# Attention rewritten for a two-layer conditioned transformer: score matmuls in two row halves, maxima six tiles ahead, head centring folded into the weights

**Profiler page.** How to read it: one execution, slowest core, us unless ns; L and a number is a source line. 1 busy time by engine, 2 the same in 40 slices (tenths; PEclk the granted TensorE clock), 3 DMA queues, 4 the chain that set the end, 5 groups by cost and what they waited for, 6 DMA issues and landing times. The chain is left out here.

```text
span 1595.7 us, 20145 instructions
## 1 busy us (share of the span) xinstructions
PE 1338.8 (84%) x7033; PEld 973.8 (61%) x7033; DVE 950.1 (60%) x1900; ACT 629.0 (39%) x1064; POOL 257.7 (16%) x164
## 2 busy tenths in 40 slices
PE   5468788888794899659889898767999999999998
PEld 1335445454342789535455554436889899888897
DVE  3757567676554765556667676536655555555445
ACT  2225455554554332124545555535433222232221
POOL 4405317155010500410001001012000000000000
PEclk9759799899897899769989998987989999999999
DMA  7031130311302200121221302102001011010000
GB/s 245 6 67 23 24 68 1 68 23 23 68 1 72 59 1 1 45 63 27 46 46 24 68 16 52 23 26 79 16 26 34 1 43 33 12 34 1 16 16 30
DMA packets 36274, 60.97 MB, mean 38 GB/s; under 512 B 4611, under 2 KB 19060, under 8 KB 36190
## 3 DMA queue, kind: packets, MB, share of 16 engines
q1 hardware_dynamic: 36190, 59.87, 14.7%
HBM read 28.67 MB, written 2.41 MB: 19 GB/s over the span
## 5 line engine op out<-in xcount | busy, mean ns | idle before, releaser
L841 DVE TENSOR_REDUCE neg_max_a<-ps_max 128x1 f32<-128x512 f32 x512 | 324.8, 683 | 112.6 <-PE ps_max L488 111.7
L674 ACT ACTIVATE probs_a<-ps_ring 128x512 f32<-128x512 f32 x512 | 282.7, 595 | 235.8 <-PE ps_ring L498 230.1
L1628 PE MATMUL ps_h<-XS_m,W_m 128*128 128x512 f32 (+1 forms) x1260 | 320.7, 400 | 4.9 <-DVE W_m L1454 4.9
L1644 PE MATMUL ps_y<-W_m,HHI_m 128*128 128x288 f32 x1440 | 295.8, 299 | 7.3 <-DVE HLO_m L1532 6.2
L498 PE MATMUL ps_ring<-STK 96*128 96x512 f32 x512 | 247.2, 486 | 54.2 <-DMA STK<-neg_max_rows_a 35.6
L1382 ACT ACTIVATE G_m<-ps_h,b1T 128x512 f32<-128x512 f32 x180 | 123.4, 688 | 406.6 <-PE ps_h L1628 404.7
L1628 PEld LDWEIGHTS ps_h<-XS_m,W_m 128*128 128x128 f32 (+1 forms) x1260 | 233.2, 192 | 48.4 <-issue 5.3
L1644 PEld LDWEIGHTS ps_y<-W_m,HHI_m 128*128 128x128 f32 x1440 | 239.4, 191 | 26.3 <-DVE HLO_m L1532 8.7
L488 PE MATMUL ps_max<-STK 96*128 96x512 f32 x512 | 230.6, 459 | 0.8
L498 PEld LDWEIGHTS ps_ring<-STK 96*128 96x128 f32 x512 | 106.0, 208 | 201.2 <-ACT probs_a L674 126.9
L1644 PE MATMUL ps_y<-W_m,HLO_m 128*128 128x288 f32 x720 | 213.6, 297 | 0.0
(11 more groups left out here) (172 smaller groups left out, 1119.9 us busy)
## 6 DMA issues: line engine op xcount, KB each, us to landing
STK<-src_a SPq DMA_DIRECT2D x192, 144.0 KB
raw_m<-in_L_cond_w SPq DMA_DIRECT2D x18, 576.0 KB, 4.0
X<-in_x SPq DMA_DIRECT2D x1, 2304.0 KB, 15.9
gates<-mod_rows SPq DMA_DIRECT2D x4, 576.0 KB, 5.1
out<-X SPq DMA_DIRECT2D x4, 576.0 KB, 3.0
raw_m<-in_L_cond_w SPq DMA_DIRECT2D x14, 144.0 KB, 2.6
wm_s<-in_L_cond_w_mod SPq DMA_DIRECT2D x1, 1728.0 KB
wm_s<-in_L_cond_w_adaln SPq DMA_DIRECT2D x1, 1728.0 KB
```

The costliest lines, as they stand in the source:

```text
L674: act.activation(probs[:, i % 2, j, :], ps_ring[:, n % RING, :], ACT.Exp, scale=SCALE).then_inc(ring_done, 1)
L841: dve.reduce_max(neg_max[:, (n % HG) * TB + n // HG:(n % HG) * TB + n // HG + 1], ps_max[:, n % MAX_RING, :], AX, negate=True).then_inc(ma ...
L1628: mm = pe.matmul(ps_h[:, c % 3, :], W1[e % n_slots][0:r, w, P * c:P * c + P], XS[0:r, x, bass.ds(b * NB, NB)], start=(m == 0), stop=(m == ...
L1644: mm = pe.matmul(ps_y[:, k, 0:C], h[:, c % 3, cols], w2[:, w, c, :], start=(c == 0 and m == 0), stop=(c == NHC - 1 and m == 2))
```

**Old kernel.**

- time, median of 3 runs: 1596.82 us (1596.64 to 1597.25)
- profiled execution: 1597.53 us, span 1595.7 us, mean granted clock 0.905
- setup: from 0 to about 85 us
- attention of layer 0: from about 90 to 490 us
- MLP of layer 0: from about 490 to 645 us
- attention of layer 1: from about 665 to 1010 us
- MLP of layer 1: from about 1010 us to the end

**Computes.**

```python
xn = _ln(x) * (1 + sc_msa[:, None, :]) + sh_msa[:, None, :]
qkv = xn @ w_qkv + b_qkv
q, k, v = split into heads
q = _ln(q, g_q)
k = _ln(k, g_k)
attn = softmax(einsum('bhqd,bhkd->bhqk', q, k) * HD ** (-0.5))
o = einsum('bhqk,bhkd->bhqd', attn, v)  # back to B x N x 288
x = x + g_msa[:, None, :] * (o @ w_proj + b_proj)
xn2 = _ln(x) * (1 + sc_mlp[:, None, :]) + sh_mlp[:, None, :]
h = gelu(xn2 @ w1 + b1)
x = x + g_mlp[:, None, :] * (h @ w2 + b2)
```

**Patch.** The two attentions are written anew. A `Plan` gives every piece of other work a step and a place in it (0 to 3), for all batches, unrolled; maxima run six steps ahead of the exponents. The stack of a head has 55 rows, and two heads of a group sit in rows 0 to 54, two in rows 64 to 118; neighbouring score matmuls take turns between the halves. The exponents have three PSUM banks and the maxima two (before: two and three). `src`, `neg_max` and its rows have two buffers, V three (layer 0) or two, and the attention's output has its own split operand. In layer 0 the head means are taken out of `w_qkv` and `b_qkv` in setup, and both gains go to one product on q; in layer 1 q and k are computed transposed, with their bias on ScalarE's eviction. The modulation moves from VectorE to ScalarE. The value matmuls of a tile come in two halves of 256 columns, at two places. `clear_stacks` only fills ones. The diff, cut to its core (the old loops are in the kernel above):

```diff
+class Plan:
+    STEPS = B * NG * TB
+    AHEAD = 6
+    HEADS_EXP, HEADS_MAX = (0, 2, 1, 3), (2, 0, 3, 1)
+    def __init__(self, head_norm):
+        batch = {"oA": (20, 0), "oB": (20, 2), "oC": (21, 0) if head_norm else (20, 3)}
+        group = {"m": (-2, 1), "o": (7, 0), "OT": (5, 0)}
+        if head_norm:
+            batch |= {f"n{i}": (-30 + i // 2, 2 * (i % 2)) for i in range(TB)}
+            batch |= {"xA": (-28, 3), "xB": (-27, 2), "xC": (-27, 3)}
+            for n, r in enumerate((-24, -23, -21, -20, -19, -17, -16, -15)):
+                batch[f"qkv{n // 2}{'ab'[n % 2]}"] = (r, 2)
+                if n % 2:
+                    batch[f"sq{n // 2}"], batch[f"hv{n // 2}"] = (r + 1, 0), (r + 1, 3)
+            batch |= {"proj0": (23, 2), "proj1": (26, 3), "proj2": (30, 3), "proj3": (35, 2)}
+            group |= {"q": (-10, 0), "k": (-10, 2)}
+        else:
+            batch |= {f"n{i}": (-18 + i // 2, 2 * (i % 2)) for i in range(TB)}
+            batch |= {"xA": (-16, 0), "xB": (-16, 2), "xC": (-16, 3)}
+            batch |= {f"V{i}": (4 * i - 9, 2) for i in range(TB)}
+            batch |= {f"proj{i}": (24 + 4 * (i // 2), 2 * (i % 2)) for i in range(TB)}
+            group |= {"k": (-11, 0), "q": (-10, 0)}
...
+        events = []
+        for b in range(B):
+            for use, (r, s) in batch.items():
+                events.append((NG * TB * b + r, s, b, use))
+            for g in range(NG):
+                for use, (r, s) in group.items():
+                    events.append((NG * TB * b + TB * g + r, s, b, f"{use}{g}"))
+        self.first, self.steps, shared = [], {}, []
+        for t, s, b, use in sorted(events):
+            t, s = self.clip(t, s, b)
+            if t is None:
+                self.first.append((b, use))
+            else:
+                self.steps.setdefault((t, s), []).append((b, use))
+            name = use.rstrip("0123456789ab") if use[0] == "q" else use.rstrip("0123456789")
+            if name in ("xA", "xB", "xC", "qkv", "q", "k", "V", "m", "o", "oA", "oB", "oC", "proj"):
+                shared.append((-self.STEPS, 0, b, use) if t is None else (t, s, b, use))
+        self.last = max(t for t, _ in self.steps)
+        self.turns = {}
+        shared.sort(key=lambda e: e[:2])
+        for n, (t, s, b, use) in enumerate(shared):
+            self.turns[b, use] = (n % 2, n // 2 + 1)
...
+    def centre(self, dve, S):
+        heads = lambda ap: ap.rearrange("p (h d) -> p h d", d=HD)
+        _, raw, rest = self.tiles[0]
+        parts = [(raw[:, 0, 0:QKW], P), (raw[:, 1, 0:QKW], P), (S["bqkv"][:, 0:QKW], P),
+                 (rest[:, 0:QKW], 3 * CR)]
+        dve.wait_ge(self.weights_in, 16 * len(self.loads))
+        self.wait_biases(dve)
+        dve.tensor_tensor(S["gain"][:, 2:3], S["gain"][:, 0:1], S["gain"][:, 1:2], ALU.mult)
+        for n, (part, rows) in enumerate(parts):
+            dve.reduce_sum(self.means[0:rows, n, :], heads(part), AX).then_inc(self.centred, 1)
+        dve.wait_ge(self.centred, 4)
+        dve.tensor_scalar(self.means[:, 0:3, :], self.means[:, 0:3, :], 1.0 / HD, None, ALU.mult
+                          ).then_inc(self.centred, 1)
+        dve.tensor_scalar(self.means[0:3 * CR, 3, :], self.means[0:3 * CR, 3, :], 1.0 / HD, None, ALU.mult
+                          ).then_inc(self.centred, 1)
+        dve.wait_ge(self.centred, 6)
+        for n, (part, rows) in enumerate(parts):
+            dve.tensor_tensor(heads(part), heads(part), self.means[0:rows, n, :].unsqueeze(2)
+                              .to_broadcast([rows, 2 * NH, HD]), ALU.subtract).then_inc(self.centred, 1)
+        dve.wait_ge(self.centred, 10)
...
-        MAX_RING, RING = 3, 2
+        MAX_RING, RING = 2, 3
...
+        src = [t(f"src{n}", [GC, 4, NB], F32R) for n in range(2)]
...
-        neg_max = t("neg_max", [P, HG * TB])
-        neg_max_rows = t("neg_max_rows", [HG * TB, P], F32R)
+        neg_max = t("neg_max", [P, 2, HG * TB])
+        neg_max_rows = [t(f"neg_max_rows{n}", [HG * TB, P], F32R) for n in range(2)]
...
+        XO = t("XO", [P, 5, NB], F32R)
+        y = t("y", [P, TB, C])
...
+            def qk_in(b, use):
+                name, g = use[0], int(use[1])
+                if head_norm:
+                    pe.wait_ge(qkn_done, b * TB + TB)
+                    at = HALVES * (NG * "qk".index(name) + g)
+                    transposes(b, use, GC, lambda i: QKN[:, i, at:at + HALVES, :, :]
+                               .rearrange("p h d j -> p (h d j)"))
+                else:
+                    cols = C * "qk".index(name) + GC * g
+                    xs_wait(b)
+                    ps, filled = fill(b, use)
+                    products(ps[0:GC, :], filled,
+                             lambda w, x, r: Wqkv[0:r, w, cols:cols + GC],
+                             lambda w, x, r: XS[b % N_XS][0:r, x, :], PAIRS)
...
+            def max_scores(t_, at):
+                b, g, i = batch_of(t_)
+                n = HG * t_ + at
+                half, jj = divmod(plan.HEADS_MAX[at], PER_HALF)
+                rows = slice(64 * half, 64 * half + M_ROW)
+                if i == 0 and at == 0:
+                    pe.wait_ge(loaded[g], LOADS * (b + 1))
+                if n >= MAX_RING:
+                    pe.wait_ge(max_done, n - MAX_RING + 1)
+                pe.matmul(ps_max[:, n % MAX_RING, :], STK[g][rows, 0, jj, P * i:P * i + P],
+                          STK[g][rows, 1, jj, :], start=True, stop=True).then_inc(max_full, 1)
+            def exp_scores(t_, at):
+                b, g, i = batch_of(t_)
+                n = HG * t_ + at
+                half, jj = divmod(plan.HEADS_EXP[at], PER_HALF)
+                rows = slice(64 * half, 64 * half + M_ROW + 1)
+                if i == 0 and at == 0:
+                    pe.wait_ge(m_loaded, M_LOADS * (b * NG + g + 1))
+                if n >= RING:
+                    pe.wait_ge(ring_done, n - RING + 1)
+                pe.matmul(ps_ring[:, n % RING, :], STK[g][rows, 1, jj, P * i:P * i + P],
+                          STK[g][rows, 0, jj, :], start=True, stop=True).then_inc(ring_full, 1)
+            def values(t_, part):
+                b, g, i = batch_of(t_)
+                cols = slice(NB // 2 * part, NB // 2 * part + NB // 2)
+                pe.wait_ge(ring_done, HG * (t_ + 1))
+                if g == 0:
+                    wait_free(pe, b, f"qkv{i}b" if head_norm else f"V{i}")
                 if i == 0:
...
+                    if t_ == 0:
+                        pe.wait_ge(inited, 1)
+                    elif part == 0:
+                        pe.wait_ge(ot_done, b * NG + g)
                 for j in range(HG):
...
+                    mm = pe.matmul(ps_out[32 * j:32 * j + HD + 1, cols], V[b % N_V][:, i, HG * g + j, :],
+                                   probs[:, i % 2, j, cols], start=(i == 0 and part == 0),
+                                   stop=(i == TB - 1 and part == 1))
                 mm.then_inc(pv_done, 1)
...
+            for t_ in range(-AHEAD, plan.last + 1):
+                for at in range(HG):
+                    if at % 2 == 0 and 0 <= t_ < STEPS:
+                        exp_scores(t_, at)
+                    if t_ + AHEAD < STEPS:
+                        max_scores(t_ + AHEAD, at)
+                    if at % 2 == 1 and 0 <= t_ < STEPS:
+                        exp_scores(t_, at)
+                    if 1 <= t_ <= STEPS and at in VALUES_AT[(t_ - 1) % TB]:
+                        values(t_ - 1, VALUES_AT[(t_ - 1) % TB].index(at))
+                    for b, use in plan.at(t_, at):
+                        if use[0:2] not in ("sq", "hv"):
+                            others(b, use)
...
+            def modulate(b, use):
+                c, rows = x_rows(use)
+                dst = xt_rest[:, :] if c == 2 else xt[:, c, :]
+                if b == 1:
+                    act.wait_ge(xs_hi, 4)
+                    act.wait_ge(xs_lo, 2)
+                    act.wait_ge(xs_lo_rest, 1)
+                else:
+                    act.wait_ge(xs_ready, 3 * (b - 1))
+                k = wait_full(act, b, use)
+                act.activation(dst, ps_shared[0:rows, k, :], ACT.Identity,
+                               bias=modT[0:rows, 0, c, b:b + 1], scale=modT[0:rows, 1, c, b:b + 1]
+                               ).then_inc(free[k], 1)
+            def squares(b, i):
+                n = b * TB + i
+                if n >= 1:
+                    act.wait_ge(h_var_done, n)
+                act.wait_ge(qk_done, n + 1)
+                act.activation(qk_sq[:, :], qk[:, i, :], ACT.Square).then_inc(sq_done, 1)
...
+            for t_ in range(-AHEAD, plan.last + 1):
+                for at in range(HG):
+                    if 0 <= t_ < STEPS:
+                        if at == 0 and t_ >= 2:
+                            act.wait_ge(pv_done, 2 * (t_ - 1))
+                        n = HG * t_ + at
+                        act.wait_ge(ring_full, n + 1)
```

(119 more changed lines are left out.)

951 lines of the change are left out of this document (412 added, 539 removed).

**Effect.** Change in run time: -7.4%.

The changed kernel takes 1479.46 us, median of 4 runs (1468.94 to 1483.40), against 1596.73 us before (1590.59 to 1597.25, 4 runs): a ratio of 0.926, 95% interval 0.921 to 0.932. The profiled execution took 1468.94 us.

The account below looks back on a forecast made before the run. The prediction took coupling between TensorE and its evictors to bound the attentions, with no engine full. VectorE work, stalls, start and end gave 315 and 266 us, 164 less; plus 7 setup and 7 coupling: 1447 us, range 1385 to 1515.

Parts of the forecast that it names:

- two scores in separate row halves run side by side and save about 59 us per attention: Both attentions: neighbouring score matmuls in rows 0 to 54 and 64 to 118 could overlap, saving TensorE about 59 us each.
- group-end stops go (21 us of waiting in the first attention): Group ends: maxima six tiles ahead remove the stops, 21 us of waiting for the row of maxima in the first attention.
- two banks for maxima stall VectorE at each product, and that a third bank helps ScalarE: PSUM: two maxima banks cover two 0.68 us reductions, so VectorE stalls; a third exponent bank carries ScalarE through short holds.
- VectorE's lighter load counts, about 30 us of it in the first attention: First attention: head sums, gain pass, mean scaling and modulation leave VectorE, about 30 us; the second loses about 20 and 7.
- The sum: First attention 400 to 315 us, second 345 to 266, together 164 less; 7 for setup and 7 for coupling give 1447.
- 7 us on the setup: Setup: centring the head means adds some 7 us.
- 7 on coupling: Whole kernel: 7 us added for coupling between engines that the profile rows do not show.
- The rival by which the time would rise to 1620 us: Attentions: no paired overlap, doubled value instructions, two maxima banks stopping TensorE at every reduction, 1620 us; slower had chance 0.05.

Follow-up runs that it names:

- halves under the same side conditions: The changed kernel with its row halves, the exponents' scale divided by 1024 and one more fill of the stacks with zeros: 1473.89 us, ratio 0.924.

**Why the prediction was right in direction and size, and wrong in its parts.**

**Main cause.** The change gains 117 us (1596.7 to 1479.5) because its schedule keeps TensorE supplied. Maxima run six tiles ahead and their rows are in the stacks when a group begins, so TensorE goes on through group ends, and nearly always at the full clock. Between the first and the last exponent of the two attentions its idle time fell from 108.9 to 20.8 us, the granted clock rose from 0.90 and 0.93 to 0.97 and 0.98, and these stretches became 149 us shorter; 41.5 us were given back ahead of the first exponents. TensorE's work didn't shrink (busy time times granted clock, an estimate, is 567 us before and 568 after over both attentions). When the rows alone were loaded at the end of a group, with the maxima as far ahead as ever, the kernel took 1686.9 us, 207 more; when the same was done with score matmuls over the whole array, 1646.6 against 1472.4. Each is more than the whole gain. The kernel before had its stops too (its exponent matmuls waited 21.3 us for the rows in the first attention), but value matmuls, projections and transposes lay over the larger part of each. The removal shows that the early rows are necessary in the new schedule; it doesn't divide the gain among the parts of the schedule, and I made no run that adds them alone to the old one.

**The forecast that two scores in separate row halves run side by side and save about 59 us per attention.** The first half is right: pairs start in the same moment in the trace. The second half is the step that failed. With score matmuls over rows 0 to 95, as before the change, and everything else kept, the kernel took 1472.4 us; with halves under the same side conditions 1473.9. From start to start the scores of both attentions did cost 55 us less with halves (not 118), but the products, transposes and values between them cost 44 us more, and the starts, where maxima have no exponents beside them, 7 us more. I priced the pair and not the passage back to the whole array. The Trainium skill says in "TensorE: Matmul & The Clock Gate", Part 3, that matmuls in distinct row groups run concurrently, with starts some 4 ns apart; the trace agrees (802.04 and 802.04 us). Its section "The mechanism" says that a weight load overlaps a running matmul only if the row group differs. The trace doesn't bear that out: with four heads of one half in a row, scores started 0.23 us apart (401.78, two of them, then 402.25) although a weight load takes 0.19 us and a score lasts 0.39, and whole-array scores did the same (799.70, two, then 800.17).

**The order of heads that breaks the pairs, and what it seemed to prove.** With the heads in the order 0, 1, 2, 3 the kernel took 1587 and 1600 us, about the time of the kernel before, and that looked as if the pairs were the whole gain. They weren't: with whole rows there are no pairs either. That order kept the passages between half and whole array, and its granted clock was only 0.87 and 0.89.

**The forecast that group-end stops go (21 us of waiting in the first attention).** The mechanism was right, the size was taken from one column. The wait for the rows was 21.3 us there, but TensorE's idle time in the exponents of that attention was 63.8 us, and its granted clock was 0.90. Putting a stop back at each group of the new schedule costs 93 us of standing and 124 us of more busy time, the latter at a granted clock of 0.75 and 0.81.

**The forecast that two banks for maxima stall VectorE at each product, and that a third bank helps ScalarE.** Neither shows: with three and two banks the kernel took 1469.6 us, within the interval of the change. What waits the evictors have barely depend on the split: 125.9 us before the maxima and 152.5 before the exponents with three and two, 133.9 and 154.1 with two and three.

**The forecast that VectorE's lighter load counts, about 30 us of it in the first attention.** It counts. Some 19 us of work put back there cost 32 us: TensorE's idle time in that stretch rose from 17.1 to 26.3 us, and its granted clock fell from 0.97 to 0.88. The sum had counted such work one for one. How much of the 117 us it brought in the other direction isn't shown.

**The sum.** It took the first attention from 400 us to 315 and the second from 345 to 266, each as VectorE's work, its stalls, and 30 us of start and end; it put 7 us on the setup and 7 on coupling. Measured in the profiled executions, from VectorE's first reduction to ScalarE's last exponential, the first attention went from 388.4 to 322.1 us, near the forecast. The second went from 356.6 to 315.1. That is the term that was mis-sized, by 49 us: VectorE's work in it was 214 us and not 186, and its idle time 101 and not 80. So the attentions gained 108 us and not 164. Setup became 5.8 us shorter, with nothing of the centring to be seen, and the part ahead of the second attention 15.6 us shorter, which I hadn't looked at. In the end 1447 us came out 32 low. It lay in the range partly by luck: the sum let VectorE set the pace because pairs were to free TensorE of 59 us per attention. They freed almost nothing, and in the second attention TensorE was busy 279 of 283 us. Idle time and clock, for which I had no terms of their own, gave the gain instead.

**The rival by which the time would rise to 1620 us.** It wanted three things: no overlap of the pairs, dearer value matmuls, and two banks that stop TensorE. The first was there with whole rows, and the kernel took 1472.4 us. Value matmuls of half the width cost next to nothing (eight of them take 0.56 us from start to start, 803.91 to 804.47; eight of full width took 1.03, 851.03 to 852.06; a tile now has sixteen, 1.12 us). The banks made no difference. The 1587 and 1600 us of the other order of heads are near 1620, but for other reasons.

**What to carry to other kernels.**

When an engine feeds two evictors, see to it that the one slow round trip (here transpose, copy and DMA, 3.2 us) starts well before it is needed: a lead of one tile less, with the rows a step later, cost 25 us; rows loaded only at the group's end cost 207 us, more than the whole rewrite had gained. Price array tiling by the stretch between two uses of the whole array, not by the pair, and test it by putting the whole array back: an order that only breaks the pairs keeps the passages, and here it also met a lower clock, so it made the pairs look worth 108 to 121 us when they were worth nothing that showed. Compare the granted clock before you compare two times. Small work on an engine that looks two thirds busy can cost more than its own duration (here 32 us for 19) where another engine has to be fed.

**What the runs showed of the hardware.**

- Two fp32r score matmuls over rows 0 to 53 or 54 and rows 64 to 117 or 118 started in the same moment; two pairs with values behind them took 0.67 us for four scores. Four in the order half 0, 0, 0, 0 took 1.12 us, and four over the whole array 1.11 us. In the latter two the middle starts are 0.23 us apart.
- Whole-array work after half-array work had its weight load held up to 0.4 us at a time, in a few cases 0.7 (29.5 us in the second exponent stretch against 5.9 with whole rows). A score after a transpose of maxima started 0.21 us later with halves and 0.04 us with whole rows. Why is not shown by any row; that it goes with the halves is.
- The granted clock was 0.97 and 0.98 when TensorE was idle 21 us of 566, and 0.75 and 0.81 when a gap of 2.9 us came once in each group. The levels in the trace are 2.4 and 1.2 GHz; these are means. In the slow stretches the same matmuls were busy 669 us instead of 545.
- Idle time alone doesn't tell the clock. With the heads in the order 0, 1, 2, 3 TensorE was idle 11 us of 692, and the granted clock was 0.87 and 0.89; with whole rows it was idle 12 us of 576, and the clock was 1.00. In the first of these the clock stayed at the lower level for 44.4 us and for 64.2 us with TensorE busy 44.4 and 63.3 us of them. What brought it back is not shown.
- Loading the stack of one group before the first maxima took twelve DMA issues of 0.8 us each, and TensorE stood 13.0 us ahead of the first attention of the changed kernel:

```profile
78.03 9.84 SPq L1177 DMA_DIRECT2D STK<-src_a  x12
89.58 0.79 PE L619 MATMUL ps_max<-STK 54*128 54x512 f32 x1 [12.98 <-DMA STK<-src_a]
```
